# Slot scalars by one turn and four small transfers, an earlier value fold, and new order lists, in a post-norm attention and mixture-of-experts layer on eight cores

## The chip, the cores and the metric

The kernel runs on one Trainium2 chip, on all 8 of its cores. Each core works on 2 of the 16 sequences and never talks to another. The metric is the device time of the slowest core, in microseconds, as the median of several executions.

## The reference

```python
# one layer, x: 16 sequences x 256 tokens x 128, float32
x = _layernorm(x + attn(x)); x = _layernorm(x + moe(x))
# attn: 2 heads of 64, causal linear attention over 128 exponential features
qp, kp = phi(x Wq * scale), phi(x Wk * scale)      # phi(x)=exp(x omega^T - 0.5|x|^2 - max)/sqrt(m)+1e-6
attn   = (causal sum of kp^T v) read by qp, over (qp . sum kp + eps), then @ Wo
h      = gamma * (x + attn - mean) / sqrt(var + 1e6) + beta
out    = relu(h @ W1 + b1) @ W2 + b2                # 128 -> 512 -> 128
# moe: 16 experts choose 32 tokens each of the 256
probs  = softmax over tokens of (silu(x @ router_w1) @ router_w2)^T     # 16 x 256
w, idx = top_k(probs, 32);  w /= sum(w)
y      = (silu(x[idx] @ w1) * (x[idx] @ w2)) @ w3   # 128 -> 256 -> 128 per expert
out    = scatter-add of y * w at idx
```

## The kernel before, in words

The two sequences of a core are b = 0 and 1, and each is two tiles of 128 tokens, t = 0 and 1. Nearly every operation is a small function of (b, t) or (b, q), where q = 0 to 3 is a quad of four experts. Every engine has its operations written out by hand in one list, which it executes in that order. Between engines there are semaphores. So the lists set the order of the work, and an operation that waits holds back all that stands behind it on its engine.

**Head.** `fold_features` multiplies Wq and Wk with omega, ACT and DVE copy the product to `wfeat` (`feature_weights`, L340 and L540). `fold_values` (L841) multiplies Wv with Wo, and DVE copies that to `wvo` (`value_weights`, L546). `project` (L858) gives the 512 feature columns of a tile, `project_values` (L869) its values. DVE takes the maxima (`maxima`, L550), ACT the exponentials (`exps`, L354), PE transposes (`transpose_features`, L878), ACT copies them back (`features`, L361), and `scores` (L887), `mask_scores` (L558) and `attend` (L896) follow. `keep_warm` (L825) is a dummy matmul on constants.

**Feed-forward and router.** `transpose_ffn` (L902), `ffn_in` (L369), `ffn_up` (L911), `relu` (L376), `ffn_down` (L921), `ffn_out` (L608). Then the router: `transpose_router` (L927), `router_in` (L387), `router_hidden` (L933), `router_silu` (L393), `transpose_silu` (L937), `silu_in` (L398), `router_logits` (L942). The layer norms use `sums` (L590), `moments` (L596), a power on POOL (`inv_std`, L258) and `normalise` (L601).

**Choice of tokens.** DVE finds 32 tokens of each of the 16 experts in four rounds of `top` (L620, eight largest), `where` (L631, their indices) and `take` (L626, strikes them out), for sequence 0 and then for sequence 1. The indices go into a block-diagonal row, three rounds on POOL (`index_row`, L271 and L278) and the last on DVE (`last_index_row`, L637). `spread` (L950) sends the row to all partitions, `one_hot` (L648) compares it with the token numbers, `gather` (L959) multiplies the tokens with it. ACT takes the sums of exponentials in `row_sums` (L412) and `chosen_exps` (L417), each group of which needs a table load, as do the silu functions.

**Experts.** `gathered` (L431), `gate_value` (L975), `gate_silu` (L436), `gated` (L676), `transpose_hidden` (L984), `hidden` (L440), `expert_down` (L996), `weighted` (L447) and `weighted_low` (L681), and `combine` (L1011, L1013), whose stationary operand `place` (L289) POOL makes in `places`. The last steps are `combined` (L687), the third layer norm and the output transfer (L212).

**Slot scalars.** `weighted` and `places` need the weight and the index of each slot with the slots on the partitions (`slot`, 128 x 2 x 4). DVE transposes the indices and the weights in two 32 x 32 turns per sequence (`turn`, L672), and for each of them ACT makes four small copies, one to each group of 32 partitions (`slots`, L426): 16 ACT instructions in all.

```python
            def slots(b, n):
                act.wait_ge(s_turn[b], n + 1)
                by_quad = turned[b][:, n, 0:E].rearrange("c (q j) -> c j q", j=EQ)
                for j in range(EQ):
                    op = act.activation(slot[b][j * CAP:(j + 1) * CAP, n, :], by_quad[:, j, :], ACT.Copy)
                op.then_inc(s_slot[b], 1)
```

**Transfers.** SP issues x, the router's and the second feed-forward weights and all expert weights in one queue. ACT issues `w_qk`, `w_vo` and the first feed-forward weights (`wf1`, L332). SP has nothing to do between the last weights and the output.

## Time and profile before

| what | value |
|---|---|
| median of 3 runs | 65.35 us (65.33 to 65.52) |
| the profiled execution's own time | 65.14 us |
| its span on the slowest core, core 0 | 63.3 us |
| spans of cores 0 to 7 | 63.3, 63.1, 63.3, 63.0, 62.4, 62.7, 62.9, 62.3 us |
| PE busy on core 0 | 55.8 us, 88% |
| DVE busy | 39.3 us, 62% |
| ACT busy | 40.6 us, 64% |
| POOL busy | 24.6 us, 39% |

The span runs from the first to the last instruction on a core. The profiled execution took 1.84 us more than its span, and the median of the runs is 0.21 us above that execution. PE's busy time counts matmuls from issue to modelled end, so that 88% does not say that PE was at its peak. Times of rows are in microseconds from the start of the span, unless marked ns.

### The profile page before, as it was taken

The page shows a single profiled execution, that of the slowest core. Times are in us where ns is not written, and L with a number is a line of the kernel's source. Part 1 is how long each engine was busy: PE and PEld are TensorE (multiplying, and loading weights), DVE is VectorE, ACT ScalarE, POOL GpSimd, SP SyncE. Part 2 cuts the span into 40 slices and gives each one's busy share as a digit, 9 for nine tenths or more (in the row PEclk, how much of TensorE's full clock was granted, in tenths as well). Part 3 has the DMA queues.
Part 4 walks back from the last instruction along what each step waited for, and adds up shares of the span by engine and source line. Part 5 has one row for each costly group of instructions (what it writes and reads, how often), then busy time and mean ns, then how long its engine had stood idle before and what let it go on. Part 6 is the DMA issues. An engine that isn't in the chain of part 4 may idle for free.

```text
span 63.3 us, 1378 instructions; the slowest of 8 cores (62.3 to 63.3 us)
## 1 busy us (share of the span) xinstructions
PE 55.8 (88%) x461; PEld 35.6 (56%) x461; DVE 39.3 (62%) x140; ACT 40.6 (64%) x123; POOL 24.6 (39%) x65
## 2 busy tenths in 40 slices
PE   4999889999999999999999879999998999997000
PEld 1335256789999997997543233317245536776000
DVE  0002433367998878385999899989154636458930
ACT  0632078899702998998448879499999998611000
POOL 6970000003330326233197449990000299602820
PEclk9999999999999999999999999999999999999955
DMA  0798943999999999998300000000000000000022
GB/s 0 201 156 173 271 127 84 270 285 375 417 339 246 295 295 310 305 321 339 124 21 0 0 10 5 0 0 0 0 0 0 10 0 0 0 0 10 0 83 83
DMA packets 3543, 8.16 MB, mean 129 GB/s; under 512 B 464, under 2 KB 2256, under 8 KB 3024
## 3 DMA queue, kind: packets, MB, share of 16 engines
q1 hardware_dynamic: 3104, 7.48, 38.6%
q10 hardware_dynamic: 432, 0.59, 3.5%
q8 instruction: 4, 0.07, 0.4%
q14 instruction: 3, 0.02, 0.1%
HBM read 7.81 MB, written 0.26 MB: 127 GB/s over the span
## 4 chain that ended last, share of the span: by engine, by line
PE 55%; ACT 13%; DVE 12%; DMA 10%; issue 2%; SPq 1%; POOL 1%; POOLq 1%; ACTq 0%
DMA xT<-in_xT 10%; PE bank L975 8%; PE bank L996 7%; PE bank L896 5%; PE bank L858 4%; PE bank L887 4%; PE bank L984 4%; PE bank L911 4%; ACT reluT L376 3%; PE bank L878 3%; PE bank L1013 3%; PE bank L869 3%; DVE idx L631 3%; PE bank L959 3%; PE bank L825 2%; PE bank L921 2%
## 5 line engine op out<-in xcount | busy, mean ns | idle before, releaser
L258 POOL TENSOR_TENSOR rstd<-mv,minus_half 128x1 f32<-128x1 f32 x12 | 6.6, 558 | 15.5 <-DVE mv L596 15.5
L289 POOL TENSOR_SCALAR place<-iota,slot 128x256 fp32r<-128x256 f32 x8 | 7.3, 916 | 7.7 <-ACT slot L426 7.7
L825 PE MATMUL bank<-const-bfloat16-1.0 128*128 128x512 bf16 x29 | 9.3, 449 | 0.8 <-PEq L1170 0.8
L975 PE MATMUL bank<-wgv,xg 128*32 128x512 f32 x64 | 8.1, 600 | 0.5 <-ACT xg L431 0.5
L354 ACT ACTIVATE feat<-bank,negmax 128x128 f32<-128x128 f32 x16 | 4.6, 374 | 2.0 <-DVE negmax L550 2.0
L550 DVE TENSOR_REDUCE negmax<-bank 128x4 f32<-128x512 f32 x4 | 2.8, 692 | 4.6 <-PE bank L858 4.6
L825 PEld LDWEIGHTS bank<-const-bfloat16-1.0 128*128 128x128 bf16 x29 | 2.8, 111 | 4.9 <-issue 4.0
L250 POOL TENSOR_TENSOR resid<-x_tok,b2r 128x256 f32<-128x256 f32 x2 | 1.5, 727 | 9.8 <-DMA b2r<-in_b 9.8
L681 DVE SCALAR_TENSOR_TENSOR yehl<-bank,slot,yehl 128x128 fp32r<-128x128 f32 x8 | 2.8, 350 | 3.6 <-ACT yehl L447 3.6
L996 PE MATMUL bank<-wdn,hT 128*32 128x128 f32 x128 | 4.9, 277 | 0.0
L376 ACT ACTIVATE reluT<-bank,cols 128x128 f32<-128x128 f32 x16 | 4.6, 371 | 0.3 <-PE bank L911 0.3
L858 PE MATMUL bank<-wfeat,xT 128*128 128x512 f32 x8 | 4.3, 615 | 0.5 <-DMA xT<-in_xT 0.5
L921 PE MATMUL bank<-wf,reluT 128*128 128x128 f32 x32 | 4.6, 277 | 0.0
L676 DVE TENSOR_TENSOR hm<-sg,bank 128x256 f32<-128x256 f32 x8 | 3.3, 417 | 2.0 <-ACT sg L436 2.0
L996 PEld LDWEIGHTS bank<-wdn,hT 128*32 128x32 f32 x128 | 3.2, 109 | 2.2 <-ACT hT L440 1.2
L911 PE MATMUL bank<-zT,wf 128*128 128x128 f32 x32 | 4.4, 275 | 0.0
L447 ACT ACTIVATE yehl<-bank,slot 128x128 fp32r<-128x128 f32 x8 | 3.0, 370 | 2.2 <-PE bank L996 2.1
L921 PEld LDWEIGHTS bank<-wf,reluT 128*128 128x128 f32 x32 | 4.2, 195 | 0.1
L911 PEld LDWEIGHTS bank<-zT,wf 128*128 128x128 f32 x32 | 4.0, 192 | 0.0
L540 DVE TENSOR_SCALAR wfeat<-bank 128x256 f32<-128x256 f32 x1 | 0.4, 425 | 5.6 <-PE bank L832 5.6
L369 ACT ACTIVATE zT<-bank,cols 128x128 f32<-128x128 f32 x4 | 1.9, 465 | 3.0 <-PE bank L902 3.0
L436 ACT ACTIVATE sg<-bank 128x256 f32<-128x256 f32 x8 | 3.1, 390 | 0.7 <-PE bank L975 0.6
(112 smaller groups left out, 127.5 us busy)
## 6 DMA issues: line engine op xcount, KB each, us to landing
wgv<-in_wgv SPq DMA_DIRECT2D x4, 1024.0 KB, 15.7
wdn<-in_wdn SPq DMA_DIRECT2D x4, 512.0 KB, 15.2
xT<-in_xT SPq DMA_DIRECT2D x2, 128.0 KB, 4.7
wf<-in_W ACTq DMA_DIRECT2D x1, 256.0 KB, 6.4
x_tok<-in_x SPq DMA_DIRECT2D x2, 128.0 KB, 6.8
wf<-in_wf SPq DMA_DIRECT2D x1, 256.0 KB, 6.4
out<-outs SPq DMA_DIRECT2D x2, 128.0 KB, 2.1
w_qk<-in_w_qk ACTq DMA_DIRECT2D x1, 192.0 KB, 3.3
```

The source lines that it names most:

```text
L258: pool.tensor_tensor(rstd[n][b][:, t:t + 1], mv[n][b][:, t, 1:2], minus_half[:, t:t + 1], ALU.pow).then_inc(s_rstd[b][t], 1)
L289: pool.tensor_scalar(place[b][:, q, :], iota[:], slot[b][:, 0, q:q + 1], None, ALU.is_equal).then_inc(s_place[b], 1)
L354: op = act.activation(feat[b][:, t, f, :], ps(b, 2 * t)[:, f * M:(f + 1) * M], ACT.Exp, bias=negmax[b][:, t, f:f + 1])
L376: op = act.activation(reluT[b][:, t, c, :], ps(b, 2 * t + 1 - pair)[:, n * P:(n + 1) * P], ACT.Relu, bias=cols[:, 2 + c:3 + c])
L676: dve.tensor_tensor(hm[b][:, q, :], sg[b][:, q, :], ps(b, q % 2)[:, EF:2 * EF], ALU.mult).then_inc(s_hm[b], 1)
L825: pe.matmul(ps(b, n), warm[:, 0:P], warm, start=True, stop=True)
L858: pe.matmul(ps(b, 2 * t), xT[:, b, t * P:(t + 1) * P], wfeat[:].rearrange("p f m -> p (f m)"), start=True, stop=True).then_inc(s_proj[b], 1)
L896: op = pe.matmul(ps(b, 2 * t + 1)[:, h * w:(h + 1) * w], score[t][b][:, h, n, :], vs[b][:, n, h, :], start=(n == 0), stop=(n == t))
L911: op = pe.matmul(ps(b, 2 * t + 1 - pair)[:, n * P:(n + 1) * P], wf1[:, c * P:(c + 1) * P], zT[b][:, t], start=True, stop=True)
L921: op = pe.matmul(ps(b, 2 * t + 1)[:, 0:D], reluT[b][:, t, c, :], wf2[:, c, :], start=(c == 0), stop=(c == FC - 1))
L975: op = pe.matmul(ps(b, q % 2)[j * CAP:(j + 1) * CAP, :], xg[b][:, e * CAP:(e + 1) * CAP], wgv[:, e].rearrange("p n f -> p (n f)"), start=T ...
L996: op = pe.matmul(ps(b, 3)[j * CAP:(j + 1) * CAP, 0:D], hT[b][:, q, c, j * CAP:(j + 1) * CAP], wdn[:, q * EQ + j, c, :], start=(c == 0), st ...
```

## The change

- **Slot scalars.** The index and the weight of a sequence stand side by side in one tile `picked`. One DVE turn takes both, where there were two. SP then issues four transfers from SBUF to SBUF, one to each group of 32 partitions, 32 bytes in each partition, in place of the eight ACT copies. SP's queue waits for `s_turn` first. To keep each transfer's source in one piece, the router's output columns are permuted on the host, and `idx_row` is laid out as quads (`by_quad`).
- **Last index row.** It counts in the same semaphore as the others, and the memsets of two tiles become one.
- **Head.** `fold_values` comes straight behind `fold_features`, and `project_values(0, 0)` ahead of `project(1, 0)`. DVE and ACT follow.
- **Feed-forward weights.** `wf1` is issued by SP behind the first tile of x instead of by ACT.
- **Order lists.** PE, ACT, DVE and POOL get new lists. There are 22 `keep_warm` matmuls where there were 29.

(The indentation is cut.)

```diff
@@ -84,6 +84,7 @@
 tok = sb("tok", [P, T])
 first_exp = sb("first_exp", [P, 1])
 ones_bf = sb("ones_bf", [E, P], BF16)
+by_quad = ident[0:E, 0:E].rearrange("e (j q) -> e q j", j=EQ)
 warm = nc.const_aps.tensor(1.0, [P, 4 * P], BF16)
...
@@ -199,6 +199,7 @@
 sp.dma_start(cols[:], d["cols"]).then_inc(s_ld_cols, 16)
 sp.dma_start(xT[:, 1], d["xT"][:, 1]).then_inc(s_ld_xT[1], 16)
 sp.dma_start(x_tok[0][:], d["x"][0].rearrange("(t p) d -> p t d", p=P)).then_inc(s_ld_x[0], 16)
+sp.dma_start(wf1[:], d["W1"]).then_inc(s_ld_f1, 16)
 sp.dma_start(rw[:], d["rw"]).then_inc(s_ld_r, 16)
 sp.dma_start(wf2[:], d["wf2"]).then_inc(s_ld_f2, 16)
 sp.dma_start(x_tok[1][:], d["x"][1].rearrange("(t p) d -> p t d", p=P)).then_inc(s_ld_x[1], 16)
...
     sp.dma_start(wdn[:, quad], d["wdn"][:, quad]).then_inc(s_ld_dn[q], 16)
+def slots(b):
+    sp.wait_ge(s_turn[b], 1)
+    for j in range(EQ):
+        sp.dma_start(slot[b][j * CAP:(j + 1) * CAP], turned[b][:, :, j * Q:(j + 1) * Q]).then_inc(s_slot[b], 16)
+slots(0)
+slots(1)
 for b in range(B):
     sp.wait_ge(s_fin[b], T)
     sp.dma_start(d["out"][b].rearrange("(t p) d -> p t d", p=P), outs[b][:]).then_inc(s_out, 16)
...
+    pool.tensor_copy(picked[b][0:E, 0, some], idx[b][:, some]).then_inc(s_idxf[b], 1)
 def index_row(b, r):
     some = slice(8 * r, 8 * r + 8)
     as_float(b, r)
     pool.wait_ge(s_idxf[b], r + 1)
-    pool.tensor_tensor(idx_row[b][:, :, some], idxf[b][0:E, some].unsqueeze(1).to_broadcast([E, E, 8]),
-                       ident[0:E, 0:E].unsqueeze(2).to_broadcast([E, E, 8]), ALU.mult).then_inc(s_row[b], 1)
+    pool.tensor_tensor(idx_row[b][:, :, :, some], picked[b][0:E, 0, some].unsqueeze(1).unsqueeze(1).to_broadcast([E, Q, EQ, 8]),
+                       by_quad.unsqueeze(3).to_broadcast([E, Q, EQ, 8]), ALU.mult).then_inc(s_row[b], 1)
 def last_as_float(b):
     as_float(b, ROUNDS - 1)
...
-    pool.wait_ge(s_slot[b], 1)
+    pool.wait_ge(s_slot[b], 16 * EQ)
     pool.tensor_scalar(place[b][:, q, :], iota[:], slot[b][:, 0, q:q + 1], None,
                        ALU.is_equal).then_inc(s_place[b], 1)
...
-residual(1)
 inv_std(1, 0, 0)
 inv_std(1, 0, 1)
 inv_std(1, 1, 0)
+index_row(0, 0)
+index_row(0, 1)
+low_part(0, 0)
 inv_std(1, 1, 1)
-low_part(0, 0)
-index_row(0, 0)
-low_part(1, 0)
-index_row(0, 1)
 index_row(0, 2)
-last_as_float(0)
 low_part(0, 1)
 index_row(1, 0)
+last_as_float(0)
+low_part(1, 0)
+index_row(1, 1)
+low_part(1, 1)
+index_row(1, 2)
+last_as_float(1)
 places(0, 0)
 places(0, 1)
-places(0, 2)
-index_row(1, 1)
-index_row(1, 2)
-low_part(1, 1)
-last_as_float(1)
 places(1, 0)
 places(1, 1)
+places(0, 2)
+places(0, 3)
 places(1, 2)
-places(0, 3)
 places(1, 3)
+inv_std(2, 0, 0)
 inv_std(2, 0, 1)
-inv_std(2, 0, 0)
 inv_std(2, 1, 0)
 inv_std(2, 1, 1)
...
@@ -329,7 +338,6 @@
 def _(act):
 act.dma_start(w_qk[:], d["w_qk"]).then_inc(s_ld_qk, 16)
 act.dma_start(w_vo[:], d["w_vo"]).then_inc(s_ld_vo, 16)
-act.dma_start(wf1[:], d["W1"]).then_inc(s_ld_f1, 16)
 act.wait_ge(s_set, 2 + T)
 act.activation(first_exp[:], minus_half[:, 0:1], ACT.Exp)
...
-def slots(b, n):
-    act.wait_ge(s_turn[b], n + 1)
-    by_quad = turned[b][:, n, 0:E].rearrange("c (q j) -> c j q", j=EQ)
-    for j in range(EQ):
-        op = act.activation(slot[b][j * CAP:(j + 1) * CAP, n, :], by_quad[:, j, :], ACT.Copy)
-    op.then_inc(s_slot[b], 1)
 def gathered(b, half):
     act.wait_ge(s_g[b], half + 1)
     act.activation(xg[b][:, half * SLOTS // 2:(half + 1) * SLOTS // 2], ps(b, 2 + half)[:, 0:SLOTS // 2],
...
     if q == 0:
-        act.wait_ge(s_slot[b], 2)
+        act.wait_ge(s_slot[b], 16 * EQ)
     act.activation(yehl[b][:, q, 0, :], ps(b, 3)[:, 0:D], ACT.Copy,
                    scale=slot[b][:, 1, q:q + 1]).then_inc(s_ye[b], 1)
 feature_weights(0)
+values(0, 0)
 exps(0, 0)
-values(0, 0)
+values(1, 0)
 exps(1, 0)
-values(1, 0)
 features(0, 0)
+exps(0, 1)
+centred_router()
 features(1, 0)
-exps(0, 1)
 values(0, 1)
-centred_router()
 exps(1, 1)
 values(1, 1)
 features(0, 1)
@@ -472,57 +471,53 @@
 relu(0, 1, 0)
 relu(0, 1, 1)
 router_in(0, 0)
-ffn_in(1, 1)
 router_silu(0, 0)
 router_in(0, 1)
-relu(1, 1, 0)
-relu(1, 1, 1)
+ffn_in(1, 1)
 router_silu(0, 1)
 silu_in(0, 0)
 router_in(1, 0)
 silu_in(0, 1)
-high_part(1, 0)
-router_in(1, 1)
+relu(1, 1, 0)
+relu(1, 1, 1)
 router_silu(1, 0)
 high_part(0, 0)
+router_in(1, 1)
+silu_in(1, 0)
 router_silu(1, 1)
-silu_in(1, 0)
 high_part(0, 1)
 silu_in(1, 1)
 row_sums(0)
-slots(0, 0)
 chosen_exps(0)
 gathered(0, 0)
+high_part(1, 0)
+gate_silu(0, 0)
 high_part(1, 1)
-gate_silu(0, 0)
 gathered(0, 1)
 gate_silu(0, 1)
+row_sums(1)
 hidden(0, 0)
-row_sums(1)
 chosen_exps(1)
-hidden(0, 1)
 gathered(1, 0)
 gate_silu(0, 2)
-slots(0, 1)
+gate_silu(0, 3)
 gate_silu(1, 0)
 weighted(0, 0)
 gate_silu(1, 1)
+hidden(0, 1)
 gathered(1, 1)
-gate_silu(0, 3)
 hidden(0, 2)
 hidden(1, 0)
 weighted(0, 1)
-slots(1, 0)
-slots(1, 1)
+hidden(0, 3)
+hidden(1, 1)
 weighted(1, 0)
+weighted(0, 2)
 gate_silu(1, 2)
-hidden(1, 1)
-hidden(0, 3)
-weighted(0, 2)
+weighted(1, 1)
+weighted(0, 3)
 gate_silu(1, 3)
-weighted(1, 1)
 hidden(1, 2)
-weighted(0, 3)
 weighted(1, 2)
 hidden(1, 3)
 weighted(1, 3)
...
-    dve.tensor_tensor(idx_row[b][:, :, some], idx[b][:, some].unsqueeze(1).to_broadcast([E, E, 8]),
-                      ident[0:E, 0:E].unsqueeze(2).to_broadcast([E, E, 8]), ALU.mult).then_inc(s_last_row[b], 1)
+    dve.tensor_tensor(idx_row[b][:, :, :, some], idx[b][:, some].unsqueeze(1).unsqueeze(1).to_broadcast([E, Q, EQ, 8]),
+                      by_quad.unsqueeze(3).to_broadcast([E, Q, EQ, 8]), ALU.mult).then_inc(s_row[b], 1)
 def one_hot(b, half):
...
-        dve.tensor_scalar(wgt[b][0:E], wexp[b][:], wrec[b][:], None, ALU.mult).then_inc(s_wgt[b], 1)
-def turn(b, n):
-    src = (idxf, wgt)[n]
-    if n == 0:
-        dve.wait_ge(s_idxf[b], ROUNDS)
-        dve.wait_ge(s_set, 3 + T + 3 * B)
-    else:
-        dve.wait_ge(s_wgt[b], 3)
-    dve.transpose(turned[b][:, n, :], src[b][:]).then_inc(s_turn[b], 1)
+        dve.tensor_scalar(picked[b][0:E, 1], wexp[b][:], wrec[b][:], None, ALU.mult).then_inc(s_wgt[b], 1)
+def turn(b):
+    dve.wait_ge(s_idxf[b], ROUNDS)
+    dve.wait_ge(s_wgt[b], 3)
+    dve.transpose(turned[b][:].rearrange("c n e -> c (n e)"), picked[b][:].rearrange("e n c -> e (n c)")).then_inc(s_turn[b], 1)
 def gated(b, q):
     dve.wait_ge(s_sg[b], q + 1)
...
     dve.tensor_reduce(y3[b][:, t, :], sum_bank(b, t).rearrange("p (n d) -> p d n", n=2), AX.X, ALU.add).then_inc(s_y3[b], 1)
 feature_weights(1)
+value_weights()
 maxima(0, 0)
-value_weights()
 maxima(1, 0)
+constants()
 maxima(0, 1)
+mask_scores(0, 0)
 maxima(1, 1)
-mask_scores(0, 0)
-mask_scores(1, 0)
 denominators(0, 0)
 reciprocals(0, 0)
+mask_scores(1, 0)
 head_sum(0, 0, 0)
 head_sum(0, 0, 1)
 sums(0, 0, 0)
@@ -714,57 +706,55 @@
 reciprocals(0, 1)
 head_sum(0, 1, 0)
 head_sum(0, 1, 1)
+denominators(1, 1)
 sums(0, 0, 1)
 moments(0, 0, 1)
-denominators(1, 1)
 reciprocals(1, 1)
 head_sum(1, 1, 0)
 normalise(0, 0, 1)
 head_sum(1, 1, 1)
 sums(0, 1, 1)
-constants()
 moments(0, 1, 1)
 ffn_out(0, 0)
 normalise(0, 1, 1)
 sums(1, 0, 0)
 moments(1, 0, 0)
 ffn_out(0, 1)
+normalise(1, 0, 0)
 sums(1, 0, 1)
 moments(1, 0, 1)
-normalise(1, 0, 0)
 ffn_out(1, 0)
-normalise(1, 0, 1)
 sums(1, 1, 0)
 moments(1, 1, 0)
 normalise(1, 1, 0)
-ffn_out(1, 1)
-sums(1, 1, 1)
+normalise(1, 0, 1)
 top(0, 0)
 take(0, 0)
+where(0, 0)
+top(0, 1)
+where(0, 1)
+ffn_out(1, 1)
+take(0, 1)
+sums(1, 1, 1)
+top(0, 2)
 moments(1, 1, 1)
-top(0, 1)
-where(0, 0)
-take(0, 1)
-where(0, 1)
-top(0, 2)
 take(0, 2)
 where(0, 2)
 top(0, 3)
 where(0, 3)
 last_index_row(0)
+normalise(1, 1, 1)
 top(1, 0)
-turn(0, 0)
 one_hot(0, 0)
+take(1, 0)
 where(1, 0)
-take(1, 0)
-normalise(1, 1, 1)
 top(1, 1)
 one_hot(0, 1)
 take(1, 1)
 where(1, 1)
 top(1, 2)
+take(1, 2)
 gated(0, 0)
-take(1, 2)
 where(1, 2)
 top(1, 3)
 weights(0, 0)
@@ -772,34 +762,33 @@
 weights(0, 1)
 last_index_row(1)
 gated(0, 1)
+weights(0, 2)
+turn(0)
 one_hot(1, 0)
-weights(0, 2)
-turn(0, 1)
-one_hot(1, 1)
 weights(1, 0)
-turn(1, 0)
-gated(0, 2)
 weights(1, 1)
 weights(1, 2)
-turn(1, 1)
+turn(1)
+one_hot(1, 1)
+gated(0, 2)
+gated(0, 3)
 gated(1, 0)
 weighted_low(0, 0)
+gated(1, 1)
 weighted_low(0, 1)
-gated(1, 1)
-gated(0, 3)
 weighted_low(1, 0)
+weighted_low(0, 2)
 gated(1, 2)
-weighted_low(0, 2)
+weighted_low(0, 3)
+weighted_low(1, 1)
 gated(1, 3)
-weighted_low(1, 1)
-weighted_low(0, 3)
 weighted_low(1, 2)
 combined(0, 0)
 combined(0, 1)
 sums(2, 0, 0)
+sums(2, 0, 1)
+weighted_low(1, 3)
 moments(2, 0, 0)
-weighted_low(1, 3)
-sums(2, 0, 1)
 moments(2, 0, 1)
 combined(1, 0)
 combined(1, 1)
...
-    pe.wait_ge(s_row[b], ROUNDS - 1)
-    pe.wait_ge(s_last_row[b], 1)
-    pe.matmul(ps(b, 1), ones_bf[:], idx_row[b][:].rearrange("p e c -> p (e c)"), start=True, stop=True).then_inc(s_bc[b], 1)
+    pe.wait_ge(s_row[b], ROUNDS)
+    pe.matmul(ps(b, 1), ones_bf[:], idx_row[b][:].rearrange("p q j c -> p (q j c)"), start=True, stop=True).then_inc(s_bc[b], 1)
 def gather(b, half):
...
 keep_warm(0, 3, 8)
 fold_features()
-keep_warm(0, 3, 2)
+fold_values()
+keep_warm(0, 3, 1)
 project(0, 0)
-fold_values()
+project_values(0, 0)
 project(1, 0)
-project_values(0, 0)
 project_values(1, 0)
 project(0, 1)
 transpose_features(0, 0)
 centre_router()
-transpose_features(1, 0)
 project(1, 1)
 scores(0, 0)
+transpose_features(1, 0)
 project_values(0, 1)
+attend(0, 0)
 scores(1, 0)
-attend(0, 0)
 project_values(1, 1)
 transpose_features(0, 1)
 attend(1, 0)
@@ -1045,41 +1033,42 @@
 ffn_up(0, 0, 0)
 ffn_up(0, 0, 1)
 ffn_up(1, 0, 0)
+ffn_up(1, 0, 1)
+transpose_ffn(0, 1)
 ffn_down(0, 0, 0)
-transpose_ffn(0, 1)
-ffn_up(1, 0, 1)
 ffn_down(0, 0, 1)
 ffn_up(0, 1, 0)
 ffn_up(0, 1, 1)
 transpose_router(0, 0)
-transpose_ffn(1, 1)
 ffn_down(1, 0, 0)
 ffn_down(0, 1, 0)
 ffn_down(0, 1, 1)
-ffn_up(1, 1, 0)
 router_hidden(0, 0)
+transpose_ffn(1, 1)
 transpose_router(0, 1)
 ffn_down(1, 0, 1)
-ffn_up(1, 1, 1)
+router_hidden(0, 1)
 transpose_silu(0, 0)
-router_hidden(0, 1)
 transpose_router(1, 0)
-ffn_down(1, 1, 0)
+ffn_up(1, 1, 0)
 transpose_silu(0, 1)
-ffn_down(1, 1, 1)
 router_logits(0, 0)
 router_logits(0, 1)
+ffn_up(1, 1, 1)
+ffn_down(1, 1, 0)
+keep_warm(0, 1, 1)
+ffn_down(1, 1, 1)
 router_hidden(1, 0)
+keep_warm(0, 1, 1)
 transpose_router(1, 1)
-keep_warm(0, 1, 3)
 transpose_silu(1, 0)
+keep_warm(0, 1, 1)
 router_hidden(1, 1)
-keep_warm(0, 1, 3)
 router_logits(1, 0)
+keep_warm(0, 1, 2)
 transpose_silu(1, 1)
 keep_warm(0, 1, 2)
 router_logits(1, 1)
-keep_warm(0, 1, 5)
 spread(0)
 keep_warm(0, 3, 4)
 gather(0, 0)
@@ -1087,31 +1076,31 @@
 keep_warm(0, 3, 2)
 gather(0, 1)
 gate_value(0, 1)
+gate_value(0, 2)
 transpose_hidden(0, 0)
-gate_value(0, 2)
 spread(1)
+gate_value(0, 3)
+gather(1, 0)
 expert_down(0, 0)
-transpose_hidden(0, 1)
-gather(1, 0)
-gate_value(0, 3)
 gate_value(1, 0)
 gate_value(1, 1)
+transpose_hidden(0, 1)
 gather(1, 1)
+transpose_hidden(1, 0)
 transpose_hidden(0, 2)
-transpose_hidden(1, 0)
 expert_down(0, 1)
-gate_value(1, 2)
+transpose_hidden(0, 3)
+transpose_hidden(1, 1)
 expert_down(1, 0)
 expert_down(0, 2)
-transpose_hidden(1, 1)
-transpose_hidden(0, 3)
+gate_value(1, 2)
+expert_down(1, 1)
+expert_down(0, 3)
 gate_value(1, 3)
-expert_down(1, 1)
 transpose_hidden(1, 2)
-expert_down(0, 3)
+combine(0, 0)
 expert_down(1, 2)
 transpose_hidden(1, 3)
-combine(0, 0)
 combine(0, 1)
 combine(0, 2)
 combine(0, 3)
...
-"rw": laid(np.concatenate([np.asarray(L0_ffn_router_w1), np.asarray(L0_ffn_router_w2)], axis=1)),
+"rw": laid(np.concatenate([np.asarray(L0_ffn_router_w1),
+                       np.asarray(L0_ffn_router_w2).reshape(HID, Q, E // Q, order="C").transpose(0, 2, 1).reshape(HID, E)],
+                      axis=1)),
 "wgv": laid(np.stack([np.asarray(L0_ffn_w1), np.asarray(L0_ffn_w2)], axis=1).transpose(2, 0, 1, 3)),
```

## Rows read from the trace of the kernel before

**Rows 1.** The page: its header, with the spans of all cores.

```profile
span 63.3 us, 1378 instructions; the slowest of 8 cores (62.3 to 63.3 us)
```

**Rows 2.** Windows of core 0: length, busy us of each engine, granted clock, DMA.

```profile
6.00:14.00 8.00, 7.54 (x36) 4.77 (x36) 3.40 (x7) 5.14 (x17) 0.00 (x0) 1.00 0.71 202
...
36.00:44.00 8.00, 7.48 (x63) 3.27 (x61) 7.69 (x29) 6.62 (x20) 5.26 (x11) 1.00 0.01 3
44.00:50.00 6.00, 5.82 (x71) 2.65 (x73) 2.67 (x11) 5.87 (x20) 0.00 (x0) 1.00 0.01 3
...
60.00:63.30 3.30, 0.00 (x0) 0.00 (x0) 0.79 (x3) 0.00 (x0) 0.48 (x1) 0.53 0.27 79
```

**Rows 3.** Timeline of core 0 in the head: start, duration, engine, line.

```profile
1.72 0.46 ACTq L332 DMA_DIRECT2D wf<-in_W  x1
...
5.63 0.42 DVE L540 TENSOR_SCALAR wfeat<-bank 128x256 f32<-128x256 f32 x1 [5.63 <-PE bank L832]
...
6.11 1.12 PE L858 MATMUL bank<-wfeat,xT 128*128 128x512 f32 x2
...
7.17 0.49 PE L841 MATMUL bank<-w_vo 64*128 64x128 f32 x4
...
8.12 1.10 PE L858 MATMUL bank<-wfeat,xT 128*128 128x512 f32 x2 [0.46 <-DMA xT<-in_xT]
```

**Rows 4.** Timeline of core 7 in the head, then its chain.

```profile
7.29 1.12 PE L858 MATMUL bank<-wfeat,xT 128*128 128x512 f32 x2
...
15.81 1.86 PE bank L887 x16
```

**Rows 5.** Timeline of core 2 in the head.

```profile
6.32 1.03 PE L858 MATMUL bank<-wfeat,xT 128*128 128x512 f32 x2
```

**Rows 6.** DMA issues of core 0: count, size, time from issue to landing.

```profile
xT<-in_xT SPq DMA_DIRECT2D x2, 128.0 KB, 4.7
...
out<-outs SPq DMA_DIRECT2D x2, 128.0 KB, 2.1
...
w_vo<-in_w_vo ACTq DMA_DIRECT2D x1, 128.0 KB, 3.3
...
cols<-in_cols SPq DMA_DIRECT2D x1, 3.0 KB, 3.0
```

**Rows 7.** The chain that ended last, core 0: start, duration, what.

```profile
1.72 6.26 DMA xT<-in_xT
...
16.61 1.86 PE bank L887 x16
...
25.77 1.28 ACT L393
...
29.82 0.30 DVE y L608
...
30.15 0.29 DVE stats L590
30.44 0.35 DVE val L620
...
35.05 0.29 DVE idx_row L637
...
58.13 0.76 DVE y L687 x2
```

**Rows 8.** Timeline of ACT on core 0, from the last table load.

```profile
44.71 1.28 ACT L436 ACT_TABLE_LOAD   x1
46.01 0.38 ACT L436 ACTIVATE sg<-bank 128x256 f32<-128x256 f32 x1
46.29 0.85 ACT L426 ACTIVATE slot<-turned 32x4 f32<-32x4 f32 x4
```

**Rows 9.** Groups by line of core 0: busy us, mean ns, idle before.

```profile
L289 POOL TENSOR_SCALAR place<-iota,slot 128x256 fp32r<-128x256 f32 x8 | 7.3, 916 | 7.7 <-ACT slot L426 7.7
...
L426 ACT ACTIVATE slot<-turned 32x4 f32<-32x4 f32 x16 | 3.3, 205 | 0.3 <-DVE turned L672 0.2
```

More of the change, by code:

```diff
@@ L134, in post_ln_layer @@
         idx = per_seq(sb, "idx", [E, CAP], U32)
-        idxf = per_seq(sb, "idxf", [CAP, CAP])
-        idx_row = per_seq(sb, "idx_row", [E, E, CAP], BF16)
+        picked = per_seq(sb, "picked", [CAP, 2, CAP])
+        idx_row = per_seq(sb, "idx_row", [E, Q, EQ, CAP], BF16)
         nmx = per_seq(sb, "nmx", [E, 1])
@@ L241, in _ @@
             for b in range(B):
-                pool.memset(idxf[b][:], 0.0).then_inc(s_set, 1)
-                pool.memset(wgt[b][:], 0.0).then_inc(s_set, 1)
+                pool.memset(picked[b][:], 0.0).then_inc(s_set, 1)
             def residual(b):
@@ L268, in as_float @@
                 if r == 0:
-                    pool.wait_ge(s_set, 3 + T + 3 * B)
+                    pool.wait_ge(s_set, 3 + T + 2 * B)
                 pool.wait_ge(s_idx[b], r + 1)
-                pool.tensor_copy(idxf[b][0:E, some], idx[b][:, some]).then_inc(s_idxf[b], 1)
+                pool.tensor_copy(picked[b][0:E, 0, some], idx[b][:, some]).then_inc(s_idxf[b], 1)
             def index_row(b, r):
@@ L294, in _ @@
             inv_std(0, 1, 0)
+            residual(1)
             inv_std(0, 0, 1)
             inv_std(0, 1, 1)
-            residual(1)
             inv_std(1, 0, 0)
@@ L653, in weights @@
                 if step == 0:
-                    dve.wait_ge(s_set, 3 + T + 3 * B)
+                    dve.wait_ge(s_set, 3 + T + 2 * B)
                     dve.wait_ge(s_sums[b], 2)
@@ L1145 @@
     HID = L0_ffn_router_w1.shape[1]
+    Q = E // (P // (2 * S // E))
     shapes = dict(B=B, S=S, D=D, M=M, DH=DH, FF=FF, E=E, EF=EF, HID=HID)
```

4 lines of the change are left out of this document (1 added, 3 removed).

## The prediction

> **What bounds the kernel now.** I looked first at the spans of the cores, because the metric is the slowest one. They differ by 1.0 us [rows 1]. The start of `project(1, 0)` explains this. On core 0 it starts at 8.12 and the block of `scores` for the second tiles at 16.61 [rows 3, 7]. On core 7 these are 7.29 and 15.81 [rows 4], which is 8.49 and 8.52 later. From there on each core needs the same time to its end: 63.3 - 8.12 = 55.2 on core 0, 62.3 - 7.29 = 55.0 on core 7 [rows 1, 3, 4]. The cores run one schedule in step, shifted by their heads. What I work out on core 0 therefore holds for all, plus or minus the head.
>
> The chain that ended last then shows which work it is. It begins with the transfer of the second half of xT, which took 6.26 us [rows 7] and left PE idle for 0.46 [rows 3]. In the window 6 to 14 PE is busy 7.54 of 8 us, and nothing but PE is on the chain up to 24. Then the chain goes over ACT and DVE: a table load at 25.77, `ffn_out` and `sums` of tile (1, 1) at 29.82 and 30.15, the first `top` at 30.44, the last index row at 35.05 [rows 7]. From 36 to 44 DVE is busy 7.69 of 8, from 44 to 50 ACT 5.87 of 6 [rows 2]. No single engine bounds the kernel over its whole length, and the order in which the lists meet decides. So I walked through the new lists by hand, each instruction at its spacing in the trace, with every wait.
>
> **Head.** `fold_values` moves from 7.17 [rows 3] to behind `fold_features`, where PE had two warm-up matmuls while it waited for `wfeat`, done at 5.63 + 0.42 = 6.05 [rows 3]. Its weights are there: issued at about 1.2, landed 3.3 later [rows 6]. So `project(0, 0)` still starts at 6.1. Its 0.96 us and the 0.43 of `project_values(0, 0)`, which comes ahead now, bring `project(1, 0)` to 7.5, if its xT is there. That is 0.62 earlier with 0.43 less left to do, together 1.05 for PE. Not all of it stays. From the first exponential at 8.0, the four groups of `exps`, three `values`, the router's copy and four `features` occupy ACT for 8.5 us, to about 16.5, and only then can `scores(1, 1)` start, which followed at 16.61 + 0.93 = 17.54 so far. PE order and this end give 16.8: **-0.7** on core 0 [rows 7].
>
> xT is the open point. 256 KB of `wf1` were issued at 1.72, in the same moment as this half of xT [rows 3, 7], and move behind it. At 200 GB/s in this window [rows 2] they are up to 1.3 us of transfer. So xT lands between 6.7 and 7.98 (no gain). I take 7.4 or earlier; core 7 had it at 7.29 even so [rows 4]. At 7.98 the chain loses 0.4 of its 0.7. `wf1` itself is needed at 20, some 10 us after it lands, and one more issue of 0.43 ahead of the other SP transfers is hidden too. The Trainium skill (DMA: Bandwidth & Descriptors, section "Issuing engines are not separate DMA queues") says that transfers of all issuing engines share the same DMA engines and interleave. By that rule alone the move of `wf1` would bring nothing, which would be the end of the range at 7.98.
>
> **Router of sequence 0.** So far `router_silu(0, 1)` stood behind four relus, and `top(0, 0)` behind `ffn_out(1, 1)` and `sums(1, 1, 1)` [rows 7]. Now both pairs stand behind. In my walk PE finishes `ffn_down(0, 1, 1)` at 25.1, the table load ends at 26.0 instead of 27.05, `router_silu(0, 1)` runs at 27.0, the logits are there at 28.45, and `top(0, 0)` starts at 28.55 instead of 30.44: **-1.9**, with the head's 0.7 in it. This is partly given back, since the two DVE operations (0.30 + 0.29 [rows 7]) now lie inside the scan, whose own length from 30.44 to 35.05 remains. The last index row starts at 28.55 + 4.61 + 0.59 = 33.8: **-1.3**. `spread(0)` needs PE to be through with `router_logits(1, 1)`, which depends on the power of tile (1, 1) on POOL. It ends at about 34.2, so `spread(0)` comes 1.2 earlier.
>
> **Middle.** DVE stays the bound up to the last index row of sequence 1 and keeps about 1.0. `one_hot(1, 0)` comes at 42.0, -0.85. ACT then has `row_sums(1)` with its table load ahead of `hidden(0, 0)`, and DVE waits for it with `weights(1, 0)` ahead of `one_hot(1, 1)`. This costs: the hot rows of the second half come at 45.2, later than before. `gather(1, 1)` was late in PE's list anyway, so little hangs on it. ACT's last table load ends at 45.4 instead of 46.0: **-0.6**. This is the narrowest place.
>
> **Slot scalars.** 16 ACT copies go, 3.3 us [rows 9]. Four of them (0.85) lay on the chain at 46.29 [rows 8], eight more (1.73) soon after, while ACT was full [rows 2]. The first four at 35.8 were beside a waiting DVE and are worth nothing. From 46 on, ACT's items follow at 0.28 (46.01 to 46.29 [rows 8]) if nothing is late and at 0.35 to 0.39, their own duration, if each waits for the previous result. With the first, `expert_down(1, 3)` starts at 54.4, with the second at 55.1, against 56.2. PE has work of its own here, so the 2.58 us never come in full.
>
> What replaces them: `turn(0)` ends at 41.7 (DVE has one turn less, 0.2). SP issues four transfers at 0.48 each, the last at 43.2. None of this kind is in the trace. The nearest rows are the outputs, from SBUF with idle DMA engines, 2.1 us, and the 3 KB of `cols` under load, 3.0 [rows 6]. DMA is idle here, 0.01 [rows 2], so I take 2.1, and 3.0 as the upper bound: slots at 45.3 to 46.2. A lower value than 2.1 would only add slack. `weighted(0, 0)` wants them at 46.3 on ACT. Sequence 1 turns at 44.55 and lands at 48.1 to 49.0, and ACT wants it at 49.1 to 49.8. Behind SP's wait stands only the output. On POOL eight `places` at 0.916 [rows 9] start at 45.3 and end by 53.6 to 54.6; `combine(1, 3)` is at 56.1. So the transfers are hidden, with 1.0 us to spare at the first place. The Trainium skill (SBUF — State Buffer, section "The DMA setup-cost knee") gives every transfer, however small, a fixed 2 us or so, which speaks against moving 0.2 us copies to DMA. By that figure the estimate is the same as by the output's row.
>
> **End.** `weighted_low(1, 3)` stands behind both `combined(0, t)` and both `sums` of sequence 0. That costs 0.2 to 0.4. `combined(1, 0)` comes at 56.55 in the tight walk and at 57.4 in the slack one, against 58.13 [rows 7]: -1.6 to -0.75. I take -1.2. From it to the end of the span nothing changes, 63.3 - 58.13 = 5.17.
>
> **Which core.** The slowest core will be another one. Core 2 starts `project(0, 0)` at 6.32 instead of 6.11 [rows 3, 5], which so far did not matter, because it waited for xT as well. It will now be 0.2 behind core 0: **-1.0** for the metric. Permuting the router's columns and the four-dimensional index rows have the same number of elements, and one memset less is before anything: 0.
>
> Sum: 63.3 - 1.0 = 62.3; with the 1.84 outside the span 64.1 for such an execution, and the median of the runs is 0.21 above it: **64.35 us**.
>
> **Rivals.**
> - *More is kept.* The -1.9 at the first `top` runs through to the end, because the scan's give-back overlaps with waits and ACT's full gain applies. 65.35 - 1.9 = 63.45. For it: ACT is nearly full from 44 to 50. Against: DVE is fuller still before. 0.13.
> - *Given back.* xT still lands at 7.98 (0.4), and the late hot rows or `weighted_low(1, 3)` take another 0.4 to 0.6: 65.1 to 65.35, no measurable or a small change. 0.18.
> - *The slots come late* (the slower side). ACT stops at `weighted(0, 0)`, and with it the silu of sequence 1, `gathered(1, 1)` and all of PE behind. The stall begins at a landing time of 3.1 us and eats the whole gain from 4.1. If the last of four transfers takes 6.3 us like xT did behind others [rows 7], the slots are there at 49.5, a stall of 3.2: 64.35 + 3.2 = 67.5. At 4.5 us it is 65.75. Against: DMA is idle in that time. 0.11.
> - *The clock falls.* There are 22 warm-up matmuls instead of 29, and PE waits in the router's stage of sequence 1 up to 0.9 us at a time. The granted clock is 1.00, that is 2.4 GHz, in the work windows, and 0.53, nearly all at 1.2 GHz, in the window after PE's last matmul [rows 2]. At the lower level, the next few microseconds of matmuls would take twice as long, some +2: 66.3. Against: no such gap is in the walk. 0.08.
>
> **From this the numbers.** The forecast has 0.50, between 63.8 and 64.9. Up to 0.3% (0.2 us) a measurement of this kernel can't tell from no change. Faster by more: 0.50 + 0.13 + 0.10 of the third case = 0.73. Same: 0.08. Slower: 0.11 + 0.08 = 0.19. The range is 63.4 to 65.75: from the first rival to a slot landing of 4.5 us. It leaves out the clock and very late slots, together about 0.15, and little below.
>
> **What would show it.** `project(1, 0)` at 7.5 on core 0, without a wait for xT; `top(0, 0)` near 28.5; the last index row near 33.8; the last silu table load of ACT ending near 45.4; slots landed before 46.3, and no idle of ACT for a DMA ahead of L447's line; `combined(1, 0)` between 56.5 and 57.4; spans within 0.5 us of 62.3. I am wrong if ACT waits for the slot transfers, if the granted clock falls below 1.00 before 58, or if `top(0, 0)` is early and `spread(1)` isn't.

## The result: slower, because the granted clock fell

| | before | after |
|---|---|---|
| median (us) | 65.44 (65.33 to 66.62, 4 runs) | 68.55 (68.46 to 68.67, 4 runs) |
| ratio, 95% interval | | 1.048 (1.045 to 1.051) |
| profiled execution: time, longest span | 65.14, 63.3 | 68.50, 66.8 |

The forecast was 64.35, from 63.4 to 65.75. Ratios with an interval leave out executions in which one die was disturbed or the time was over 1.5% above the kernel's fastest, and medians count all.

The page of the kernel after, for core 6 (66.6 us; core 1, the slowest, took 66.8): span, busy time, the clock in 40 slices, the chain that ended last by engine, and one group.

```profile
span 66.6 us, 1351 instructions; the slowest of 8 cores (65.8 to 66.8 us)
...
PE 60.3 (91%) x454; PEld 39.9 (60%) x454; DVE 39.3 (59%) x138; ACT 38.4 (58%) x107; POOL 24.6 (37%) x63
...
PEclk9999998888888888888888888888888888888865
...
PE 85%; DMA 6%; DVE 2%; POOL 1%; POOLq 1%; ACT 1%; issue 0%
...
...
L298 POOL TENSOR_SCALAR place<-iota,slot 128x256 fp32r<-128x256 f32 x8 | 7.3, 924 | 5.8 <-DMA slot<-turned 5.8
```

The row PEclk drops after six slices, at about 10 us, and does not come back. PE now makes up 85% of the chain. The windows of core 1 (length, busy us of PE, PEld, DVE, ACT, POOL, granted clock, DMA share, GB/s) give the place:

```profile
6.00:14.00 8.00, 7.99 (x38) 5.34 (x35) 4.12 (x9) 5.68 (x20) 0.72 (x1) 0.91 0.97 278
8.00:9.00 1.00, 1.00 (x5) 0.50 (x4) 0.40 (x2) 0.94 (x4) 0.00 (x0) 1.00 1.05 346
9.00:10.00 1.00, 1.00 (x4) 0.46 (x3) 0.89 (x3) 1.00 (x5) 0.00 (x0) 1.00 1.04 375
10.00:11.00 1.00, 1.00 (x8) 0.98 (x7) 0.69 (x1) 1.00 (x5) 0.57 (x1) 0.85 1.06 352
11.00:12.00 1.00, 1.00 (x4) 0.39 (x3) 0.00 (x0) 1.00 (x5) 0.16 (x1) 0.81 1.00 266
36.00:44.00 8.00, 7.53 (x44) 2.61 (x41) 7.64 (x29) 6.19 (x16) 3.60 (x12) 0.81 0.01 2
44.00:50.00 6.00, 6.00 (x54) 2.40 (x51) 3.38 (x12) 5.11 (x13) 1.23 (x2) 0.81 0.05 3
```

Before, the same windows had 1.00 [rows 2]. On all eight cores the fall comes between 9.7 and 10.4 us. 0.81 of 2.4 GHz is 1.95 GHz, neither 2.4 nor 1.2. The head itself had done what it was to do; the timeline of core 1 and two pieces of its chain:

```profile
6.47 1.13 PE L847 MATMUL bank<-wfeat,xT 128*128 128x512 f32 x2
...
7.43 0.59 PE L858 MATMUL bank<-wvo,xT 128*128 128x256 f32 x2
...
7.86 1.02 PE L847 MATMUL bank<-wfeat,xT 128*128 128x512 f32 x2
```

```profile
16.76 2.14 PE bank L876 x16
...
61.75 0.75 DVE y L678 x2
```

`project(1, 0)` (7.86) has no wait for xT any more [rows 3]. The block of `scores` starts at 16.76, against 16.61, and its 16 matmuls take 2.14 instead of 1.86 [rows 7]; `combined(1, 0)` comes at 61.75 instead of 58.13. The Trainium skill (TensorE: Matmul & The Clock Gate, section "Part 1: The HAM clock gate") describes a peak-current limiter that takes a die to 13/16 of the clock when three of its cores run dense matmuls. The level agrees with the 0.81 here; that the whole die is taken does not, as the second profile of this kernel shows.

### The profile page after: what moved, and what is told of

Read it like the earlier page. It is cut to its first block, busy times and chain, and to the rows that moved or that the text cites. A ratio compares the mean times of both kernels' runs of the same rounds, so it can differ in the third digit from the quotient of the medians.

```text
span 66.6 us, 1351 instructions; the slowest of 8 cores (65.8 to 66.8 us)
## 1 busy us (share of the span) xinstructions
PE 60.3 (91%) x454; PEld 39.9 (60%) x454; DVE 39.3 (59%) x138; ACT 38.4 (58%) x107; POOL 24.6 (37%) x63
## 4 chain that ended last, share of the span: by engine, by line
PE 85%; DMA 6%; DVE 2%; POOL 1%; POOLq 1%; ACT 1%; issue 0%
PE bank L963 13%; PE bank L984 7%; PE bank L900 7%; PE bank L910 7%; PE bank L814 6%; DMA w_qk<-in_w_qk 6%; PE bank L847 5%; PE bank L885 5%; PE bank L876 5%; PE bank L972 4%; PE bank L947 4%; PE bank L867 3%; PE bank L1001 3%; PE bank L858 3%; PE bank L931 2%; PE bank L922 2%
## 5 line engine op out<-in xcount | busy, mean ns | idle before, releaser
L963 PE MATMUL bank<-wgv,xg 128*32 128x512 f32 x64 | 9.6, 703 | 0.5 <-ACT xg L430 0.5
L814 PE MATMUL bank<-const-bfloat16-1.0 128*128 128x512 bf16 x22 | 8.6, 506 | 0.8 <-PEq L1162 0.8
L984 PE MATMUL bank<-wdn,hT 128*32 128x128 f32 x128 | 5.4, 308 | 0.0
L910 PE MATMUL bank<-wf,reluT 128*128 128x128 f32 x32 | 5.3, 311 | 0.0
L900 PE MATMUL bank<-zT,wf 128*128 128x128 f32 x32 | 5.1, 311 | 0.0
L910 PEld LDWEIGHTS bank<-wf,reluT 128*128 128x128 f32 x32 | 4.8, 224 | 0.4 <-ACT reluT L384 0.4
L900 PEld LDWEIGHTS bank<-zT,wf 128*128 128x128 f32 x32 | 4.7, 224 | 0.3 <-issue 0.3
L972 PEld LDWEIGHTS bank<-ident,hm 128*128 128x128 f32 x16 | 1.8, 149 | 3.6 <-DVE hm L667 2.1
L876 PEld LDWEIGHTS bank<-featT 128*128 128x128 f32 x24 | 3.6, 223 | 0.6 <-ACT featT L369 0.4
L885 PE MATMUL bank<-vs,score 128*128 128x129 f32 x24 | 3.9, 308 | 0.0
```

Source lines behind the costliest of these rows:

```text
L814: pe.matmul(ps(b, n), warm[:, 0:P], warm, start=True, stop=True)
L876: op = pe.matmul(ps(b, 2 * t)[:, at:at + P], featT[b][:, H + h, n, :], featT[b][:, h, t, :], start=True, stop=True)
L885: op = pe.matmul(ps(b, 2 * t + 1)[:, h * w:(h + 1) * w], score[t][b][:, h, n, :], vs[b][:, n, h, :], start=(n == 0), stop=(n == t))
L900: op = pe.matmul(ps(b, 2 * t + 1 - pair)[:, n * P:(n + 1) * P], wf1[:, c * P:(c + 1) * P], zT[b][:, t], start=True, stop=True)
L910: op = pe.matmul(ps(b, 2 * t + 1)[:, 0:D], reluT[b][:, t, c, :], wf2[:, c, :], start=(c == 0), stop=(c == FC - 1))
L963: op = pe.matmul(ps(b, q % 2)[j * CAP:(j + 1) * CAP, :], xg[b][:, e * CAP:(e + 1) * CAP], wgv[:, e].rearrange("p n f -> p (n f)"), start=T ...
```

## The experiments

Eighteen runs of thirteen kernels were made on four chips, B to E; A is the chip of the comparison above. On B to E the mean granted clock of every core is on record for each execution. There are 29 of 186 executions in which at least two cores average 0.88 or less; in all others every core has 0.93 or more. These 29 I count as fallen. All took 68 us or more, but two executions on D took 69.0 and 69.1 without such a core and are not counted. In the three profiles of fallen executions (that of chip A, n_again and n_latepause) the clock goes to 0.81 between 9.4 and 10.4 us and stays there to PE's end.

In all 29 the fallen cores come in whole pairs: 0 and 1, 2 and 3, 4 and 5, or 6 and 7. One pair fell in 23 of them, two pairs in six; on chip A all eight cores fell.

| chip | before | kernels: fallen of all |
|---|---|---|
| A | 0 of 4, by their times | after 4 of 4 |
| B | 0 of 43 | after 0 of 6, n_fill2 0 of 6, n_pause 0 of 10, n_oldhead 0 of 10, b_newhead 0 of 11, b_wf1sp 1 of 10 |
| C | 0 of 7 | after 6 of 6, b_fullhead 3 of 5, n_wf1act 0 of 4, n_halfwarm 0 of 4 |
| D | 0 of 12 | n_wf1act2 4 of 7, n_nokw1 4 of 6, n_slotsact 4 of 8, n_oldorder 0 of 6 |
| E | 1 of 7 | after 1 of 4, n_latepause 5 of 6, n_pause2 0 of 4, n_fill 0 of 4 |

Names with n_ start from the kernel after, with b_ from the kernel before.

There are short falls too, in three of the seventeen other profiles, again on both cores of a pair: `n_again3` (cores 6 and 7, from 14 to 18 us), `b_newhead` (4 and 5, from about 14.5 to 21) and `n_slotsact` (6 and 7, from 54 us to PE's end). The windows of `n_again3`, core 6, and of `b_newhead`, core 4, with PE busy throughout:

```profile
13.00:14.00 1.00, 1.00 (x10) 0.90 (x9) 0.81 (x4) 1.00 (x5) 0.00 (x0) 0.99 0.98 221
14.00:18.00 4.00, 4.00 (x33) 4.00 (x31) 3.60 (x13) 1.40 (x3) 1.27 (x3) 0.81 0.94 287
18.00:19.00 1.00, 1.00 (x11) 1.00 (x11) 0.93 (x5) 0.39 (x1) 0.55 (x1) 1.00 1.07 422
```

```profile
15.00:20.00 5.00, 5.00 (x39) 5.00 (x38) 4.43 (x17) 1.17 (x3) 1.12 (x2) 0.81 0.99 257
```

So chip B isn't free of the fall; there it is short. Executions without a profile hint at the same: on B the lowest pair averages 0.971 or less in 6 of 11 of b_newhead, 4 of 6 of the kernel after, 2 of 6 of n_fill2, 1 of 10 of b_wf1sp (beside its fallen one), and in none of 43 of before, 10 of n_oldhead and 10 of n_pause. I drew that limit after seeing the numbers, and on D one execution of the kernel before is below it through a single core, so it is a hint and not a count of falls.

### The same kernel again

No edit. On record before the runs:

> The changed kernel as it is, once more, beside the other kernels of this group. If the lowered clock belongs to this kernel, it is at 0.81 again from about 10 us on, with 68 to 69 us. If it belonged to the chip or the hour of the first measurement, the clock is 1.00 and the time near 64.0.

> The kernel after the change once more, on the chip of the next three, as their measure. Theory (the head of the new order lowers the granted clock): most executions at 68 to 69 us. Rival (it hangs on the chip or the day): most below 66.

> The kernel after the change again, as the measure of the next one. It was at 68 us or more in 6 of 6 executions on one chip and in 1 of 4 on the last, so a share between a quarter and all is expected here.

The share of falls that I expected on E and B did not come: one of four, then none of six. Medians 68.49 on C, 65.23 on E (63.74 to 68.52) and 64.62 on B, there beside 64.95 of before, ratio 0.983 (0.978 to 0.988). The same kernel is thus 4.8% slower than before on chip A, and on chip B faster by 0.5% by the medians and by 1.7% by that ratio, which rests on three of its six executions. The first of the three profiles shows both clocks in one execution (spans and mean clocks by core):

```profile
core 0: 66.5 us, clock 0.839
core 1: 66.4 us, clock 0.835
core 2: 63.2 us, clock 0.982
core 3: 61.3 us, clock 1.000
core 4: 61.3 us, clock 0.985
core 5: 61.0 us, clock 0.996
```

Cores 0 and 1 fell and the other two of their die did not. This is the price, from one execution: 66.5 - 61.3 = 5.2 us, with the kernel otherwise the same. Against the 63.3 of before, -2.0 + 5.2 = +3.2; the medians on chip A differ by 3.11.

### Parts of the head

`n_oldhead` takes all head lists of the kernel before (PE, ACT, DVE, `wf1` by ACT) and keeps everything else of the change. `b_newhead` is the kernel before with the new head order alone, `b_wf1sp` with `wf1` by SP alone, `b_fullhead` with both. The edits of PE and of the transfer:

```diff
-            keep_warm(0, 3, 2)
-            project(0, 0)
             fold_values()
-            project(1, 0)
+            keep_warm(0, 3, 1)
+            project(0, 0)
             project_values(0, 0)
+            project(1, 0)
...
-            act.dma_start(wf1[:], d["W1"]).then_inc(s_ld_f1, 16)
...
+            sp.dma_start(wf1[:], d["W1"]).then_inc(s_ld_f1, 16)
```

> The changed kernel with the head of the kernel before: fold_values behind project(0, 0), project(1, 0) ahead of project_values(0, 0), the old lists of PE, ACT and DVE up to the scores, wf1 issued by ACT. All else is as changed. If the denser head is what lowers the granted clock (theory head), the clock stays at 1.00 up to 58 and the time is 64.6 to 65.2. If the seven missing warm-up matmuls or the slot transfers lower it (rival), it falls to 0.81 again and the time is 68 or more.

> The kernel before with only the new order of the head on PE, ACT and DVE; wf1 stays with ACT. Theory head: the clock falls to 0.81 at about 10 us and the time is 68 to 69. Rival (it is the rest of the change): the clock stays at 1.00 and the time is 64.7 to 65.3.

> The kernel before with only wf1 moved to SP behind the first tile of x. xT's second half then lands within 5 us of its issue on every core, and project(1, 0) doesn't wait on cores 0 to 2: 65.0 to 65.2 at clock 1.00. If the wait for xT on some cores is what kept the clock up (a form of theory head), it falls to 0.81 and the time is about 68.5.

> The kernel before with the whole new head: order and wf1 by SP. No pause is left in its head, as in the changed kernel. Theory missing pause: the clock falls to 0.81 at about 10 us, 68 to 69. Rival (the later parts matter): 1.00 and 64.3 to 64.8.

Ratios: n_oldhead 0.994 (0.990 to 0.997), b_newhead 0.990 (0.985 to 0.995), b_wf1sp 0.995 (0.992 to 0.999). The medians are 64.96, 65.53 and 64.99, with 65.14 of before beside them: over all its executions b_newhead is no faster. In the three of them in which a pair averages between 0.934 and 0.954, its cores need 63.1 to 63.7 us, most others 61.4 to 62.5. b_fullhead on chip C: 69.6, 65.68, 63.86, 69.8, 69.53. The slot transfers, the router's columns and the lists behind the head are not needed for the fall: the kernel before with the complete new head has it in three of five executions. The first three ran on chip B, where the kernel after has only short falls. There the expected 68 to 69 us of b_newhead did not come, but the hints of short falls go with the new order: 10 of 17 executions of b_newhead and the kernel after together, none of 53 of the old order with `wf1` by ACT (before and n_oldhead).

Two splits of the head did run beside kernels that fell. `n_wf1act` and `n_wf1act2` are the kernel after with `wf1` by ACT again, `n_oldorder` the kernel after with the old order of the head and `wf1` by SP.

> The changed kernel with wf1 issued by ACT again. xT's second half lands late on some cores, so PE pauses there ahead of project(1, 0), as in the kernel before. If it is the lack of such pauses that lowers the clock, it stays at 1.00, at 64.3 to 65.0; if it is the order of the head, it falls to 0.81, at 68.5.

> The changed kernel with wf1 issued by ACT, again and with more executions. The clock stays at 1.00 and the time is 63.8 to 65.2, a ratio of 0.98 to 0.99 to the kernel before. If the lowered clock is only rarer without the move of wf1, one execution in five or more is at 68.5.

> The changed kernel with the old order of the head, and wf1 by SP as changed. xT is early, so PE has no wait for it. If any head without that wait lowers the clock, most executions are at 68 or more. If it takes the new order as well (values and features projected in turn without a gap), nearly all stay at 1.00, at 64.0 to 64.8.

n_wf1act 64.82 (no fall beside after's six of six), n_wf1act2 68.49 (four of seven), against the expected 63.8 to 65.2: the early xT is not needed for the fall either, though it may make it likelier. n_oldorder 65.08, ratio 0.987 (0.979 to 0.994), 0 of 6 on the chip where three kernels with the new order fell in 12 of 21. Its windows, core 3:

```profile
7.00:8.00 1.00, 1.00 (x6) 0.60 (x6) 0.73 (x2) 0.00 (x1) 0.00 (x0) 1.00 1.03 287
8.00:9.00 1.00, 1.00 (x5) 0.58 (x4) 0.54 (x2) 1.00 (x4) 0.00 (x0) 1.00 0.87 238
9.00:10.00 1.00, 1.00 (x5) 0.70 (x4) 0.44 (x1) 0.96 (x5) 0.00 (x0) 1.00 0.36 82
10.00:11.00 1.00, 1.00 (x8) 0.63 (x5) 0.53 (x1) 0.98 (x5) 0.00 (x0) 1.00 0.11 18
```

PE is busy without a gap here too, as in the windows of the fallen core above. So "PE has no pause" does not separate the heads.

### Less or more before the fall, and a pause

```diff
 n_halfwarm:
-            keep_warm(0, 3, 8)
+            keep_warm(0, 3, 4)
 n_nokw1, behind fold_values():
-            keep_warm(0, 3, 1)
 n_pause, n_pause2, in project(b, t):
+                if b == 1 and t == 0:
+                    pe.wait_ge(s_negmax[0], 1)
 n_fill, n_fill2, at the same place:
+                if b == 1 and t == 0:
+                    keep_warm(1, 0, 2)
+                    pe.wait_ge(s_negmax[0], 1)
 n_latepause, at the same place:
+                if b == 1 and t == 1:
+                    pe.wait_ge(s_ft[0], 1)
```

> The changed kernel with 4 warm-up matmuls at the start instead of 8, so PE idles from about 2.6 us until the weights are there and its clock may rise to 2.4 GHz later. If the load up to 10 us decides, the clock stays at 1.00 after that and the time is 64 to 65; if only the projections' density decides, it falls to 0.81 at 68.5 or more.

> The changed kernel without the one warm-up matmul behind fold_values, so that PE idles there for 0.2 us until wfeat is copied. If the smallest pause is enough, the clock stays at 1.00 in most executions, at 64 to 65. If it takes a pause of half a microsecond, the time is 68.5 in nearly all.

> The changed kernel with one wait more: project(1, 0) waits for the maxima of tile (0, 0), which leaves PE idle for about 0.5 us between 7 and 8 us. Theory head, if it is the lack of any pause: the clock stays at 1.00 and the time is 64.5 to 65.0. If the load itself lowers the clock and not the missing pause, it falls to 0.81 all the same, at 68.5 to 69.

> The kernel after with the wait of 0.44 us ahead of project(1,0), once more. Theory: no execution above 67 us, median 64.5 to 65.5, where the kernel without the wait is at 68 to 69 on the same chip. Rival (the ten executions of the first time had luck): some above 68.

> The kernel with the pause, but PE works through it: two warm-up matmuls of 512 columns (about 0.43 us at the full clock) ahead of project(1,0), so that everything behind starts as late as with the pause, and PE does not idle. Theory A (it was TensorE's idle time that kept the clock): most executions at 68 to 69 us again. Theory B (it was that the work behind came 0.44 us later, against the transfers and the other cores): all below 67, median as with the pause.

> The kernel with the delay of project(1,0) filled by two warm-up matmuls, which was at 68 us or more in 0 of 4 executions on the last chip, where the kernel without it was there in 1 of 4. Theory A (TensorE's idle time keeps the clock): the same share at 68 us and more as the kernel after. Theory B (the later work behind keeps it, or the warm-up matmuls load TensorE less than the work they put off): none, median 64 to 65.5 us, whatever the kernel after does beside it.

> The kernel after with a wait of about 0.5 us behind the point at which the clock fell: project(1,1) waits for the first turned features, so PE idles from about 10.7 to 11.2 us, and nothing ahead of it changes. Theory (what decides is what TensorE did before about 10 us): most executions at 68 to 69 us. Rival (any gap in the dense stretch from 5 to 20 us will do): most below 66.

| kernel | median (us) | before beside it | ratio |
|---|---|---|---|
| n_halfwarm | 65.45 | 65.58 | |
| n_nokw1 | 68.60 | 65.69 | |
| n_pause | 65.18 | 65.14 | 0.984 (0.977 to 0.990), from 2 of 10 executions |
| n_pause2 | 64.07 | 65.99 | 0.979 (0.972 to 0.986) |
| n_fill | 64.35 | 65.99 | 0.982 (0.973 to 0.991) |
| n_fill2 | 64.31 | 64.95 | 0.989 (0.985 to 0.993) |
| n_latepause | 69.07 | 65.99 | |

n_halfwarm has the strongest contrast: on chip C, where the kernel after fell in 6 of 6, half the initial warm-up matmuls gave 0 of 4. PE then waits for `w_qk` without work, on core 1 from 3 to 5 us. What PE does in its first microseconds thus matters, some 5 us ahead of the fall. But the edit changes more than the early work. The first projection now takes 1.91 on seven of the eight cores, where in the kernel after it takes 1.04 to 1.13, and `project(1, 0)` starts at 7.7 to 9.6 instead of 6.9 to 7.9. On core 1:

```profile
7.00 1.91 PE L847 MATMUL bank<-wfeat,xT 128*128 128x512 f32 x2
```

A later and slower head can have kept the clock as well as less work before it; this run doesn't separate the two. One warm-up matmul less behind `fold_values` (n_nokw1, 4 of 6) did not keep the clock. n_latepause puts PE's idle time behind the fall. Windows and timeline of its core 2 (in brackets the idle time ahead and what ended it):

```profile
9.00:10.00 1.00, 0.99 (x7) 0.64 (x5) 0.68 (x2) 1.00 (x5) 0.00 (x0) 0.94 1.02 366
10.00:11.00 1.00, 0.53 (x1) 0.34 (x2) 0.03 (x1) 1.00 (x4) 0.69 (x1) 0.81 1.17 393
```

```profile
10.47 1.34 PE L849 MATMUL bank<-wfeat,xT 128*128 128x512 f32 x2 [0.48 <-ACT featT L369]
```

The clock falls before 10 us, and 0.48 us of idle time right behind do not bring it back: five of six fell, on a chip where the pause ahead of `project(1, 0)` (0 of 4) and the filled pause (0 of 4) did not. n_fill's PE does not pause at all; timeline of its core 0, with the two warm-up matmuls at 7.13:

```profile
6.70 0.59 PE L861 MATMUL bank<-wvo,xT 128*128 128x256 f32 x2
7.13 0.60 PE L814 MATMUL bank<-const-bfloat16-1.0 128*128 128x512 bf16 x2
7.65 1.12 PE L850 MATMUL bank<-wfeat,xT 128*128 128x512 f32 x2
```

My theory after the first runs, that PE's idle time of 0.44 us protects the clock, gets no support here: on chip E pause and filled pause gave the same. Up to the fall n_latepause is the kernel after, so the plain head fell on chip E in 1 of 4 and 5 of 6, together 6 of 10, and the head with the delay, filled or not, in 0 of 8. That speaks for the delay of the work behind, but it is one chip. On B the pause has no hint of a short fall in 10 executions, the filled one has it in 2 of 6 and the plain head in 4 of 6, so there the idle time may still matter; with these few executions that stays undecided. The load of the transfers does not decide it either. In n_latepause core 3 fell as well, at a DMA share of 0.44 from 9 to 10 us, while n_fill's core 0 kept 1.00 at 1.13:

```profile
9.00:10.00 1.00, 1.00 (x7) 0.68 (x6) 0.68 (x4) 1.00 (x5) 0.00 (x0) 0.90 0.44 54
```

```profile
9.00:10.00 1.00, 1.00 (x4) 0.45 (x4) 0.78 (x3) 0.76 (x3) 0.00 (x0) 1.00 1.13 373
```

### The slot scalars without transfers

`n_slotsact` keeps the single turn and copies on ACT, with `wf1` by ACT, so n_wf1act2 is its pair on the same chip.

```diff
-                for j in range(EQ):
-                    sp.dma_start(slot[b][j * CAP:(j + 1) * CAP], turned[b][:, :, j * Q:(j + 1) * Q]).then_inc(s_slot[b], 16)
...
+                for j in range(EQ):
+                    op = act.activation(slot[b][j * CAP:(j + 1) * CAP], turned[b][:, :, j * Q:(j + 1) * Q], ACT.Copy)
```

> wf1 by ACT, and the slot scalars copied by ACT again, but from the one turn: four copies of both scalars for a sequence, placed behind gate_silu(1, 0) and behind gathered(1, 1), in place of the transfers. If ACT's time is what the slot change gains, this is 0.4 to 0.9 us slower than with the transfers. If PE sets the pace behind the first gather, as the chain of the changed kernel at full clock says, the two are within 0.2 us, and this one may be ahead, since it has no wait of 0.7 us for a transfer.

Median 69.28 with the falls in it. In the two profiles of unfallen executions (at the full clock up to 54 us) the median of the cores is 63.05 against 61.6 with the transfers: 1.5 us, more than either case expected (0.4 to 0.9, or within 0.2). The rows of core 2: ACT's copies, and PE's transposes of `hm` on the chain behind them; then the same transposes with the transfers.

```profile
45.61 0.85 ACT L424 ACTIVATE slot<-turned 32x8 f32<-32x8 f32 x4
...
47.61 0.85 ACT L424 ACTIVATE slot<-turned 32x8 f32<-32x8 f32 x4
48.48 0.66 ACT L438 ACTIVATE hT<-bank 128x256 f32<-128x256 f32 x2
```

```profile
49.01 0.69 PE bank L973 x4
```

```profile
46.89 0.68 PE bank L972 x4
```

Eight copies are 1.7 us on ACT, just where ACT feeds PE. PE comes 2.1 us later, 0.8 of which was there before the copies: the last table load starts at 43.51 against 42.73. The remaining 1.3 is near the difference of the medians. With one turn, the transfers are thus worth 1.3 to 1.5 us over copies in these places, from one profile each.

## Why the prediction was wrong, and where it was right

**The step that failed** is the walk's first assumption, "each instruction at its spacing in the trace": it took the granted clock of 1.00 for given, although the change makes the head denser. The term that was left out has the size 5.2 us, with the sum's -2.0 beside it.

**The rival "the clock falls"** (0.08) had the mechanism the wrong way round. It looked for too little work of PE and for 1.2 GHz, found "no such gap", and priced 66.3. What came was a fall to 0.81 in a stretch in which PE is fully busy, and it held to PE's end. In n_halfwarm the clock held with less early work of PE, though with a later and slower head.

**The other steps** can be read at the full clock, in n_again3, core 0. DVE's timeline: first `top`, last index row, `one_hot(1, 0)`, `combined(1, 0)`. ACT's: last table load and first `weighted`.

```profile
28.59 0.42 DVE L615 MAX8 val<-bank 16x8 f32<-16x256 f32 x1
...
33.67 0.42 DVE L632 TENSOR_TENSOR idx_row<-idx,ident 16x128 bf16<-16x128 uint32 x1
...
41.40 0.64 DVE L643 TENSOR_TENSOR hot<-bank,tok 128x512 fp32r<-128x512 f32 x1
...
56.33 0.76 DVE L678 TENSOR_REDUCE y<-bank 128x128 f32<-128x256 f32 x2 [0.37 <-PE bank L1001]
```

```profile
43.39 1.28 ACT L435 ACT_TABLE_LOAD   x1
...
45.49 0.38 ACT L446 ACTIVATE yehl<-bank,slot 128x128 fp32r<-128x128 f32 x1
```

| step | forecast | measured |
|---|---|---|
| `project(1, 0)` | 7.5 | 7.86 |
| `top(0, 0)` | 28.55 | 28.59 |
| last index row | 33.8 | 33.67 |
| `one_hot(1, 0)` | 42.0 | 41.40 |
| last table load ends | 45.4 | 44.67 |
| `combined(1, 0)` | 56.55 to 57.4 | 56.33 |

- *Head.* `wfeat` was ready later (`project(0, 0)` at 6.32, not 6.1); no wait for xT, as taken.
- *Router* right within 0.15. *Middle* mis-sized by 0.6 to 0.7, too little gain.
- *Slot scalars.* Hidden, as forecast. The rows of `slot`: SP's issues, POOL's places, then the landing.

```profile
L216 SPq DMA_DIRECT2D slot<-turned x8: 595/597/713, 41.5 to 46.1; - x8
...
L298 POOL TENSOR_SCALAR place<-iota,slot x8: 920/922/940, 45.8 to 53.0; 128x256 fp32r<-128x256 f32 x8
...
DMA to landing us min/median/max: 1.7/1.8/2.3
```

  An issue costs 0.60 instead of 0.48, a landing 1.8 instead of 2.1. The last of the first four, issued at 41.5 + 3 x 0.6 = 43.3, is there at 45.1 by the median, ahead of 45.49. The rival "the slots come late" did not cost anything. But the margin is smaller than the 1.0 us forecast, because ACT arrives earlier, and the sign "ACT waits for the slot transfers" did show, for those of sequence 1: on one core of eight here by 0.40, on three of n_again2 and four of n_wf1act by up to 0.75, with a landing of up to 3.2 in n_wf1act. On none of these cores is the wait on the chain that ended last. The Trainium skill (SBUF — State Buffer, section "The DMA setup-cost knee") gives about 2 us for any small transfer; 1.8 agrees.
- *Which core* was mis-sized: the effect of late weights is not 0.2. In this same profile core 4 needs 63.1 where the others have 60.1 to 61.4. Its timeline, and below it the windows of n_nokw1, core 0:

```profile
6.03 0.80 PE L830 MATMUL bank<-w_vo 64*128 64x128 f32 x4
...
7.17 1.92 PE L847 MATMUL bank<-wfeat,xT 128*128 128x512 f32 x2
8.87 0.93 PE L858 MATMUL bank<-wvo,xT 128*128 128x256 f32 x2
```

```profile
7.00:8.00 1.00, 0.68 (x3) 0.37 (x2) 0.67 (x2) 0.25 (x1) 0.00 (x0) 0.78 0.90 237
8.00:9.00 1.00, 1.00 (x2) 0.34 (x1) 0.00 (x0) 0.00 (x0) 0.00 (x0) 0.50 0.56 172
```

  The first projection takes 1.92 instead of 1.02 to 1.27 (the other cores of the same run). Its windows show 1.00 all the same, so that it ran at half the clock is a guess, after n_nokw1, where the row says it: 0.50, that is 1.2 GHz. In both PE had idled before, until `w_qk` landed. In n_nokw1 late `w_qk` and slow start together cost 64.0 and 64.9 on two cores against 61.0 to 61.4 on four others.
- *Around the span* lay not 1.84 us in each profile, but 1.7 to 2.7 (65.78 - 63.1 = 2.7 in n_again3). Together with such a slow core this is why a gain of 2.0 on core 0 left 0.33 between the medians on chip B: over the six executions the longest span has the median 62.4 against 63.1 of before there, and what lies around it the median 2.3 against 1.8. That 64.62 on chip B comes near the forecast 64.35 is therefore luck in part: the cores gained more than the sum had, and the slow core and the time around the span took it back.

**Left open.** What in the new order makes the fall likelier: neither a gapless PE, nor the early xT, nor the transfers' load explains it alone. Whether the delay of 0.44 us would protect on chips A and C. And why the kernel after falls on chips A and C in each execution, for the rest of the kernel, and on B only for some microseconds. The old order isn't safe either: the kernel before fell once on E (71.0 us, four cores at 0.82 to 0.87), b_wf1sp once on B (70.5, four cores at 0.85 to 0.86). Executions of 67.9 and 69.0 of the kernel before on D are something else: one core alone is slow, at a mean clock of 0.96, and no run says why.

## What to carry to other kernels

Where a change packs the head of all cores more densely with matmuls, the clock belongs into the sum with a price of its own (here +5.2 us against a gain of 2), and one profile at the full clock doesn't show that it will hold. Test such a change in several executions on several chips, and keep the version with the most stable head: `n_oldorder`, 0.987 (0.979 to 0.994) of before with 0 of 6 fallen where the new order fell in 12 of 21, or the pause and the filled pause, with 0 of 14 and 0 of 10 fallen. None of the three ran on the chips where the kernel after always fell. A look at the pairs of cores shows short falls that the time of an execution hides. Scalars that ACT would copy on a full stretch may go by small transfers if SP is free and there are 4 to 5 us to the first reader (four issues of 0.6, then a landing of 1.8, at most 3.2).

## What was unexpected of the hardware

- A third granted level, 0.81 (1.95 GHz), comes on both cores of a pair (0 and 1, 2 and 3, 4 and 5, 6 and 7) with PE busy, in each of 29 fallen executions on four chips. In the profiles of three fallen executions it begins between 9.4 and 10.4 us and stays, over idle times of 0.5 us too. In two others it begins at 14 and 14.5 us and goes back to 1.00 after 4 and about 6 us, with PE as busy as before.
- It depends on the chip or its state: 4 of 4, 6 of 6, 1 of 4 and 0 of 6 executions of one kernel fell to the end.
- The price is smaller than the clock ratio: PE's work from 10 to 56 us would grow by 1/0.81 - 1 = 23%, some 10 us by that estimate; 5.2 came. DVE is as busy from 36 to 44 us as before (7.64 us against 7.69), so a part of the stretch seems to be set by engines that keep their pace; no run takes this apart.
